# Second attention of a transformer kernel: stacks of 24 to 32 rows in separate 32-row strips of the PE array, and the exponential's factor from a register

## The chip, the cores and the metric

The kernel runs on 1 core of one Trainium2 chip, in one launch. The metric is the device time in microseconds (us). Engines as the profile names them: PE (TensorE, matmuls) with PEld (its weight loads), DVE (VectorE), ACT (ScalarE), POOL (GpSimd) and SP (SyncE, which here only issues DMAs).

## The reference, cut to what matters

Six layers follow each other on 2048 tokens of 128 features: a mixture of experts, the first attention, the same experts again, a second mixture of experts, the second attention, and those experts again. The two attentions are full softmax attentions; the batches and lengths written in the reference's setup do not hold, x has the shape (1, 2048, 128). The second attention, on which the change bears most, is:

```
qkv = (x @ Wqkv).reshape(b, l, 3, H, DH)          # H = 16 heads, DH = 8, l = 2048
q, k, v = (qkv[:, :, 0], qkv[:, :, 1], qkv[:, :, 2])
q = q * cos + rotate_half(q) * sin
k = k * cos + rotate_half(k) * sin
scores = jnp.einsum('bqhd,bkhd->bhqk', q, k) * scale
attn = jax.nn.softmax(scores, axis=-1)
out = jnp.einsum('bhqk,bkhd->bqhd', attn, v)
```

The first attention has 8 heads of 32 features.

## The kernel before

Both attentions go through `scores_phase` (line 160), with the names a1s_... in the first and a2s_... in the second. A head has 2048 x 2048 scores. Each of q and k is split into two fp16 parts, and a score is the sum of products of parts, `sh.terms` of line 92: three terms in the first attention (3 x 32 = 96 rows of contraction), four in the second (4 x 8 = 32 rows). The parts lie above each other in stacks in SBUF: mq and mk for the maxima, sq and sk for the scores. Both kinds of stack are 96 rows high in both attentions (`ROW_MAX`); in the second one the rows 32 to 95 are zeros, set by DVE at lines 486 to 493. Rows 96 and 97 of sq and sk carry the row maximum in two fp16 parts and a constant, so that the score matmul gives score minus maximum at once.

Three kinds of work run beside each other, one head apart:

- **Maximum.** A turn "m" is two matmuls (line 361) of a 128-query tile against 2 x 512 keys into one of two slots of ps_m, and one DVE reduction of the 1024 columns (line 498). A head has 32 such turns. When they are done, DVE splits the maxima, a turn "t" transposes them on PE (line 368), DVE copies them (line 516), and SP sends them to DRAM and back into rows 96 and 97 of sq (lines 289 and 291).
- **Scores and exponential.** A head of the second attention has 64 chunks, 128 keys by 512 queries. Chunk q is one matmul (line 384) into bank q modulo 3 of ps_s, and waits until the exponential of chunk q-3 has left that bank. ACT then takes exp(scale x score) into probs (line 464); the scale is a [128,1] column in SBUF, all_score_scale.
- **Probabilities times v.** Four chunks make a step (two in the first attention). After the chunks of step s PE multiplies the probabilities of step s-1 with v (line 397), in 4 column groups of 32 at once; in fp32 each is two instructions, so x8 a step. A head has 16 steps.

The order on PE is written out by hand in `step` and `round_turns`: a chunk, then a turn, and so on. In the second attention the usual step is: chunk, m, chunk, m, chunk, chunk, probabilities times v. In round 10 of a head the turn t stands after the third chunk; in round 15 a turn "x", four fp32 transposes of the head's output (line 375), stands after the first. DVE reads x at lines 524 and 528; ACT copies the output out of ps_o before it (line 470). PE, DVE and ACT take their work strictly in this order, so a turn that waits for DVE holds back all that PE has behind it. The first head's 32 maxima and 12 turns of the second head's run ahead of all scores. Heads run in a hardware loop of two each; the last two are written out.

SP's order is: at the start the stacks; then for each head the next head's score stack, the max stack of the head after that, and the maximum rows of the next.

Of the kernel before, what the change touches and what calls it, by code (L numbers as in the profile page):

```python
# [77 lines left out]
class AttnShape:  # L78


    def __init__(self, heads, hd, units):
        self.H, self.HD = heads, hd
        self.R = heads * hd
        self.RH = self.R // P
        self.U = units
        self.G = NC4 // units
        self.W = P // self.G
        self.STEPS = units * NT
        self.CH = self.STEPS * self.G
        self.MPS = 32 // self.STEPS  # L90

        self.terms = [(0, 0), (0, 1), (1, 0)] + ([(1, 1)] if hd * 4 <= 96 else [])
        self.ROW_MAX = 96
        self.SUM_MAX = 2.0 ** 15
# [65 lines left out]
def scores_phase(nc, prefix, sh, parts_q, parts_k, max_dram, v_all, attn_tok, ident, ident_h, exp_scale):  # L160
# [11 lines left out]
    with ExitStack() as ctx:  # L172
        sc = Scope(nc, ctx, prefix)
        ROW_MAX = sh.ROW_MAX
        TERM_ROWS = len(sh.terms) * HD
        LOAD = 2 * 16 * len(sh.terms)
# [18 lines left out]
        mcleared = sc.sem("mcleared")  # L195
        scleared = sc.sem("scleared")
# [75 lines left out]
        @block.sync  # L272
        def _(sp):
            def load(stack_q, stack_k, h, sem):
                for r, (a, b) in enumerate(sh.terms):
                    rows = slice(r * HD, (r + 1) * HD)
                    sp.dma_start(stack_q[rows, :], parts_q[a, bass.ds(h * HD, HD), :]).then_inc(sem, 16)
                    sp.dma_start(stack_k[rows, :], parts_k[b, bass.ds(h * HD, HD), :]).then_inc(sem, 16)

            def load_max_stack(h, par):  # L280
                load(mq[par], mk[par], h, mstack_in[par])

            def load_score_stack(h, par):
                load(sq[par], sk[par], h, sstack_in[par])
# [12 lines left out]
            if TERM_ROWS < ROW_MAX:  # L297
                sp.wait_ge(scleared, 1)
            load_score_stack(0, 0)
            if TERM_ROWS < ROW_MAX:  # L300
                sp.wait_ge(mcleared, 2)
            load_max_stack(1, 1)
            if TERM_ROWS < ROW_MAX:

                sp.wait_ge(scleared, 2)
            load_max_rows(0, 0)

            def one(h, par, kind, loads):
                if kind != "last":

                    sp.wait_ge(s_done, h * CH + 1)
                    load_score_stack(h + 1, 1 - par)
                if kind == "loop":

                    sp.wait_ge(m_done, turn_base(h) + 1)
                    load_max_stack(h + 2, par)
                if kind != "last":
                    load_max_rows(h + 1, 1 - par)

            run_rounds(sp, one)  # L320

        @block.gpsimd
        def _(pool):
            for i in range(2):

                pool.memset(sk[i][ROW_MAX:ROW_MAX + 2, :], -sh.SUM_MAX).then_inc(own_step, 1)
                pool.wait_ge(own_step, 2 * i + 1)
                pool.memset(vh[i][:, :, HD:], 0.0).then_inc(own_step, 1)
                pool.wait_ge(own_step, 2 * i + 2)
# [18 lines left out]
        def _(pe):  # L348
            def turn(number, slot, kind, what, h, par, loads):

                pe.wait_ge(m_used, number + 1)
                if kind == "m":
                    ahead, c = what
                    of = (par + ahead) % 2
                    if c == 0:

                        pe.wait_ge(mstack_in[of], loads(ahead) * LOAD)
# [20 lines left out]
            def score_chunk(h, par, q):  # L378
# [5 lines left out]
                pe.matmul(ps_s[:, q % SBANKS, :], sk[par][0:ROW_MAX + 2, kt * P:(kt + 1) * P],  # L384
                          sq[par][0:ROW_MAX + 2, col:col + BANK], start=True, stop=True).then_inc(s_done, 1)
# [15 lines left out]
            def step(h, par, s, between, before, loads_of):  # L401

                if s == 0:

                    pe.wait_ge(sstack_in[par], loads_of * LOAD)
                    pe.wait_ge(maxrow_in[par], loads_of * 16)
# [47 lines left out]
        def _(act):  # L454
            act.sem_inc(exp_done, SBANKS)
            act.sem_inc(o_copied, 1)

            def exps(h, s):
                for q in range(s * G, (s + 1) * G):
                    act.wait_ge(s_done, h * CH + (q + 1))  # L460
                    if q == s * G:
# [3 lines left out]
                                   scale=exp_scale).then_inc(exp_done, 1)  # L465
# [19 lines left out]
        def _(dve):  # L485
            if TERM_ROWS < ROW_MAX:
                for i in range(2):
                    for stack in (mq[i], mk[i]):
                        last = dve.memset(stack[0:ROW_MAX, :].bitcast(U32), 0)
                    last.then_inc(mcleared, 1)  # L490
                    for stack in (sq[i], sk[i]):
                        last = dve.memset(stack[0:ROW_MAX, :].bitcast(U32), 0)
                    last.then_inc(scleared, 1)
# [1588 lines left out]
```

## Time and profile before

| | us |
|---|---|
| median of 3 runs | 2396.81 |
| lowest and highest run | 2394.68, 2397.55 |
| the profiled execution's span | 2398.5 |

| engine | busy us | share |
|---|---|---|
| PE | 1918.2 | 80% |
| DVE | 1451.7 | 61% |
| ACT | 1243.6 | 52% |
| POOL | 408.9 | 17% |

The page gives no other time of the profiled execution than its span. The second attention's scores_phase runs from 1260 to 2070 us of the span, a third of the kernel; the first one's from 195 to 770. A matmul's end is modelled from its pipeline, so a PE that is shown busy is not PE at its peak; the starts of matmuls that follow each other tell its pace. The granted clock (PEclk) is a share of 2.4 GHz: 1.00 is 2.4 GHz and 0.50 is 1.2 GHz.

### The profile page before, as it was taken

Reading aid. Unit: us, or ns where it says so; the run is one execution under the profiler, and the core shown is the slowest. Engines: PE = TensorE matmul, PEld = TensorE weight load, DVE = VectorE, ACT = ScalarE, POOL = GpSimd, SP = SyncE. Lnnn points to the kernel's source line nnn. Section 1 sums busy time; section 2 is a strip of 40 time slices with the busy share of each in tenths; the row PEclk is TensorE's granted clock in tenths of the full one; section 3 lists DMA queues with packets and bytes.
Section 4 is the critical chain, followed back from the end, with each engine's and each line's share of the span. In section 5 each row is a group of like instructions: output and inputs, shape, how many; then the busy total and the mean of one; then the engine's idle time right before and its main releaser. Section 6 shows DMA issues by size and latency. Waiting matters only on the chain. (4 is left out here: it accounts for less than half of the span.)

```text
span 2398.5 us, 35111 instructions
## 1 busy us (share of the span) xinstructions
PE 1918.2 (80%) x10194; PEld 855.7 (36%) x10196; DVE 1451.7 (61%) x2554; ACT 1243.6 (52%) x2198; POOL 408.9 (17%) x480
## 2 busy tenths in 40 slices
PE   3977999999999593776347999999999999747730
PEld 3951222222223592376221232233233322325730
DVE  5447665666641545744369788888888885283522
ACT  1441566666676241132110888888888889612310
POOL 1221000000000222276540000000000000007736
PEclk9986899999999795888665999999999999878965
DMA  4122111111000114047320000000000000003642
GB/s 171 36 65 75 27 27 27 27 27 27 14 1 21 35 32 145 14 141 130 104 68 14 15 13 9 12 15 9 9 14 13 9 9 5 14 5 101 154 86 62
DMA packets 84427, 106.96 MB, mean 45 GB/s; under 512 B 15042, under 2 KB 65474, under 8 KB 83571
## 3 DMA queue, kind: packets, MB, share of 16 engines
q1 hardware_dynamic: 71538, 79.69, 10.7%
q0 software_dynamic: 12800, 26.24, 5.9%
q8 instruction: 37, 0.61, 0.1%
q14 instruction: 52, 0.42, 0.1%
HBM read 65.84 MB, written 27.46 MB: 39 GB/s over the span
## 5 line engine op out<-in xcount | busy, mean ns | idle before, releaser
L464 ACT ACTIVATE a2s_probs<-a2s_ps_s,all_score_scale 128x512 f32<-128x512 f32 x1024 | 638.7, 685 | 159.6 <-PE a2s_ps_s L384 156.6
L498 DVE TENSOR_REDUCE a2s_half_max<-a2s_ps_m 128x1 f32<-128x1024 f32 x512 | 602.7, 1219 | 120.3 <-PE a2s_ps_m L361 120.3
L464 ACT ACTIVATE a1s_probs<-a1s_ps_s,all_score_scale 128x512 f32<-128x512 f32 x512 | 325.9, 684 | 223.1 <-PE a1s_ps_s L384 216.8
L498 DVE TENSOR_REDUCE a1s_half_max<-a1s_ps_m 128x1 f32<-128x1024 f32 x256 | 311.4, 1223 | 168.8 <-PE a1s_ps_m L361 168.0
L384 PE MATMUL a2s_ps_s<-a2s_sq,a2s_sk 98*128 98x512 f16 x1024 | 353.1, 384 | 8.8 <-ACT a2s_probs L464 6.8
L361 PE MATMUL a2s_ps_m<-a2s_mk,a2s_mq 96*128 96x512 f16 x1024 | 324.3, 400 | 20.6 <-DMA a2s_mk<-parts_k 13.4
L397 PE MATMUL a1s_ps_o<-a1s_probs,a1s_vh 128*64 128x512 f32 x1024 | 279.3, 624 | 0.6 <-ACT a1s_o_sb L470 0.2
L397 PE MATMUL a2s_ps_o<-a2s_probs,a2s_vh 128*32 128x512 f32 x2048 | 273.6, 606 | 0.3 <-ACT a2s_probs L464 0.3
L384 PEld LDWEIGHTS a2s_ps_s<-a2s_sq,a2s_sk 98*128 98x128 f16 x1024 | 97.2, 96 | 322.1 <-ACT a2s_probs L464 239.0
L384 PE MATMUL a1s_ps_s<-a1s_sq,a1s_sk 98*128 98x512 f16 x512 | 192.7, 389 | 3.7 <-ACT a1s_probs L464 3.7
L361 PE MATMUL a1s_ps_m<-a1s_mk,a1s_mq 96*128 96x512 f16 x512 | 170.8, 419 | 15.0 <-DMA a1s_mk<-parts_k 8.5
L361 PEld LDWEIGHTS a2s_ps_m<-a2s_mk,a2s_mq 96*128 96x128 f16 x1024 | 96.9, 99 | 144.9 <-DVE a2s_half_max L498 43.5
L384 PEld LDWEIGHTS a1s_ps_s<-a1s_sq,a1s_sk 98*128 98x128 f16 x512 | 46.5, 96 | 239.6 <-ACT a1s_probs L464 209.7
L334 POOL COPY a2s_vh<-a_v_all 128x128 f32 (+1 forms) x16 | 4.6, 292 | 714.2 <-PE a2s_ps_o L397 714.1
L1238 POOL DMA_INDIRECT m4g_x_places<-xn_rows,all_token_at x96 | 91.6, 954 | 65.3 <-DVE all_token_at L1305 32.6
L1238 POOL DMA_INDIRECT m3g_x_places<-xn_rows,all_token_at x96 | 91.7, 955 | 64.8 <-DVE all_token_at L1305 32.6
L397 PEld LDWEIGHTS a1s_ps_o<-a1s_probs,a1s_vh 128*64 128x64 f32 x1024 | 51.0, 135 | 108.6 <-issue 82.1
L334 POOL COPY a1s_vh<-a_v_all 128x512 f32 (+1 forms) x8 | 4.8, 611 | 441.1 <-PE a1s_ps_o L397 441.1
L397 PEld LDWEIGHTS a2s_ps_o<-a2s_probs,a2s_vh 128*32 128x32 f32 x2048 | 40.3, 108 | 102.1 <-ACT a2s_probs L464 89.0
L361 PEld LDWEIGHTS a1s_ps_m<-a1s_mk,a1s_mq 96*128 96x128 f16 x512 | 48.4, 101 | 75.2 <-DVE a1s_half_max L498 39.3
L619 POOL DMA_INDIRECT a2q_got<-y_by_expert,all_place x64 | 61.1, 955 | 47.4 <-POOLq L54 28.2
L619 POOL DMA_INDIRECT fin_got<-y_by_expert,all_place x64 | 60.4, 943 | 50.2 <-PEq L1926 31.0
(487 smaller groups left out, 2268.0 us busy)
## 6 DMA issues: line engine op xcount, KB each, us to landing
all_experts<-in_L_experts SPq DMA_DIRECT2D x1, 6144.0 KB, 20.3
m3g_x_in<-m3g_x_places SPq DMA_DIRECT2D x24, 256.0 KB
y_by_expert<-m3e_y SPq DMA_DIRECT2D x24, 256.0 KB, 3.6
m4g_x_in<-m4g_x_places SPq DMA_DIRECT2D x24, 256.0 KB, 3.2
y_by_expert<-m4e_y SPq DMA_DIRECT2D x24, 256.0 KB
all_experts<-in_L_w SPq DMA_DIRECT2D x1, 4104.0 KB
xn_rows<-all_xn SPq DMA_DIRECT2D x4, 1024.0 KB, 5.1
a1s_mq<-parts_q SPq DMA_DIRECT2D x24, 128.0 KB, 2.8
```

Source lines behind the costliest of these rows:

```text
L334: pool.tensor_copy(vh[par][:, :, 0:HD], v_all[:, :, bass.ds(h * HD, HD)]).then_inc(v_in, 1)
L361: last = pe.matmul(ps_m[:, slot, b * BANK:(b + 1) * BANK], mq[of][0:ROW_MAX, t * P:(t + 1) * P], mk[of][0:ROW_MAX, col:col + BANK], start= ...
L384: pe.matmul(ps_s[:, q % SBANKS, :], sk[par][0:ROW_MAX + 2, kt * P:(kt + 1) * P], sq[par][0:ROW_MAX + 2, col:col + BANK], start=True, stop= ...
L397: last = pe.matmul(ps_o[g * W:(g + 1) * W, :], vh[par][:, kt, :], probs[:, (s * G + g) % SLOTS, :], start=(kt == 0), stop=(kt == NT - 1))
L464: act.activation(probs[:, q % SLOTS, :], ps_s[:, q % SBANKS, :], ACT.Exp, scale=exp_scale).then_inc(exp_done, 1)
L498: dve.reduce_max(half_max[:, of, c // 2, c % 2:c % 2 + 1], ps_m[:, slot, :], AX.X).then_inc(m_used, 1)
L619: pool.indirect_dma_start(self.got[:, n % self.RING, :], None, self.y_dram, bass.IndirectOffsetOnAxis(ap=self.place[:, k, t:t + 1], axis=0))\
L1238: pool.indirect_dma_start(rows, None, self.xn_dram, bass.IndirectOffsetOnAxis(ap=self.token_at[:, t:t + 1], axis=0))\
```

## The change

In the second attention (`sh.tiled`) the stacks are made as short as they can be and are laid twice, in 32-row strips that start at different partitions. The score stacks drop the term (1, 1), hold 3 x 8 = 24 rows and the two rows of the maximum (26 in all), and lie at partitions 0 and 96; even chunks use the first copy, odd ones the second. The max stacks keep four terms, 32 rows, and lie at 32 and 64; the first matmul of a turn uses one copy, the second the other. So all four strips of the PE array are in use. The zeros are no longer needed, and DVE's 8 memsets go; POOL fills the strips of sk with the constant, 4 x 32 rows where it was 2 x 2 rows. SP sends each part twice. The first attention keeps its stacks and places. In both attentions ACT loads the scale into a register once and each exponential takes it from there.

```diff
-        self.terms = [(0, 0), (0, 1), (1, 0)] + ([(1, 1)] if hd * 4 <= 96 else [])
-        self.ROW_MAX = 96
+        self.terms = [(0, 0), (0, 1), (1, 0)]
+        self.tiled = hd * 4 <= 32
+        if self.tiled:
+            self.max_terms = self.terms + [(1, 1)]
+            self.max_at = (32, 64)
+            self.score_at = (0, 96)
+        else:
+            self.max_terms = self.terms
+            self.max_at = (0, 0)
+            self.score_at = (0, 0)
+        self.MAX_K = len(self.max_terms) * hd
+        self.SCORE_K = len(self.terms) * hd
...
+            def load(stack_q, stack_k, h, sem, terms, places):
+                for at in places:
+                    for r, (a, b) in enumerate(terms):
+                        rows = slice(at + r * HD, at + (r + 1) * HD)
...
-                sp.dma_start(sq[par][ROW_MAX:ROW_MAX + 2, :],
-                             max_dram.rearrange("(a t) n -> a (t n)", a=2)).then_inc(maxrow_in[par], 16)
-
-            if TERM_ROWS < ROW_MAX:
-                sp.wait_ge(mcleared, 1)
+                for at in score_places:
+                    sp.dma_start(sq[par][at + SCORE_K:at + SCORE_K + 2, :],
+                                 max_dram.rearrange("(a t) n -> a (t n)", a=2)).then_inc(maxrow_in[par], 16)
+
             load_max_stack(0, 0)
-            if TERM_ROWS < ROW_MAX:
-                sp.wait_ge(scleared, 1)
+            sp.wait_ge(shift_set, 2 * len(score_places))
             load_score_stack(0, 0)
...
+                        rows = slice(sh.max_at[b], sh.max_at[b] + MAX_K)
                         last = pe.matmul(ps_m[:, slot, b * BANK:(b + 1) * BANK],
-                                         mq[of][0:ROW_MAX, t * P:(t + 1) * P],
-                                         mk[of][0:ROW_MAX, col:col + BANK], start=True, stop=True)
+                                         mq[of][rows, t * P:(t + 1) * P],
+                                         mk[of][rows, col:col + BANK], start=True, stop=True)
...
-                pe.matmul(ps_s[:, q % SBANKS, :], sk[par][0:ROW_MAX + 2, kt * P:(kt + 1) * P],
-                          sq[par][0:ROW_MAX + 2, col:col + BANK], start=True, stop=True).then_inc(s_done, 1)
+                rows = slice(sh.score_at[g % 2], sh.score_at[g % 2] + SCORE_K + 2)
+                pe.matmul(ps_s[:, q % SBANKS, :], sk[par][rows, kt * P:(kt + 1) * P],
+                          sq[par][rows, col:col + BANK], start=True, stop=True).then_inc(s_done, 1)
...
+            scale = act.alloc_register(f"{prefix}_exp_scale")
+            act.reg_load(scale, exp_scale[0:1, 0:1].bitcast(I32))
...
-                                   scale=exp_scale).then_inc(exp_done, 1)
+                                   scale=scale).then_inc(exp_done, 1)
```

The order of the matmuls on PE and of the work of DVE in the steps stays; SP's and POOL's change. This is SP's queue at the head of the loop over heads in the second attention, before: the score stack of the next head (sq, sk), 8 DMAs, ahead of the max stack.

```order
236 L277 DMA a2s_sq<-parts_q 8x2048
237 L278 DMA a2s_sk<-parts_k 8x2048
238 L277 DMA a2s_sq<-parts_q 8x2048
239 L278 ISA
240 L278 DMA a2s_sk<-parts_k 8x2048
241 L277 DMA a2s_sq<-parts_q 8x2048
242 L278 DMA a2s_sk<-parts_k 8x2048
243 L277 DMA a2s_sq<-parts_q 8x2048
244 L278 DMA a2s_sk<-parts_k 8x2048
```

And the same place after the change.

```order
258 L289 DMA a2s_sq<-parts_q 8x2048
259 L290 ISA
260 L290 DMA a2s_sk<-parts_k 8x2048
261 L289 DMA a2s_sq<-parts_q 8x2048
262 L290 DMA a2s_sk<-parts_k 8x2048
263 L289 DMA a2s_sq<-parts_q 8x2048
264 L290 DMA a2s_sk<-parts_k 8x2048
265 L289 DMA a2s_sq<-parts_q 8x2048
266 L290 DMA a2s_sk<-parts_k 8x2048
267 L289 DMA a2s_sq<-parts_q 8x2048
268 L290 DMA a2s_sk<-parts_k 8x2048
```

It is now 12 DMAs (of which the first two stand ahead of the piece); the max stack behind it has 16 in place of 8, and the maximum rows come back in 2 in place of 1: 31 DMAs a head where there were 18.

POOL's queue at the start of the second attention's scores_phase, before (sk is the score stack of k, vh the values of a head):

```order
97 L326 MEMSET a2s_sk 2x2048
98 L328 MEMSET a2s_vh 128x16x24
99 L330 MEMSET a2s_vh 128x16
100 L326 MEMSET a2s_sk 2x2048
101 L328 MEMSET a2s_vh 128x16x24
102 L330 MEMSET a2s_vh 128x16
103 L334 COPY a2s_vh<-a_v_all 128x16x8 x2
```

And after:

```order
96 L332 MEMSET a2s_sk 32x2048 x4
97 L335 MEMSET a2s_vh 128x16x24
98 L337 MEMSET a2s_vh 128x16
99 L335 MEMSET a2s_vh 128x16x24
100 L337 MEMSET a2s_vh 128x16
101 L341 COPY a2s_vh<-a_v_all 128x16x8 x2
```

All fills of sk stand ahead now, and SP waits for them (shift_set) ahead of the first score stack.

## Rows read from the trace of the kernel before

**Rows 1.** Groups by line, 1330 to 2040 us: busy, mean ns, idle before.

```profile
L464 ACT ACTIVATE a2s_probs<-a2s_ps_s,all_score_scale 128x512 f32<-128x512 f32 x969 | 605.6, 684 | 97.7 <-PE a2s_ps_s L384 95.3
L498 DVE TENSOR_REDUCE a2s_half_max<-a2s_ps_m 128x1 f32<-128x1024 f32 x468 | 550.9, 1219 | 119.3 <-PE a2s_ps_m L361 119.3
```

**Rows 2.** Timeline of one step: start us, us, engine, line, operation [idle before, releaser].

```profile
1537.90 0.39 PE L384 MATMUL a2s_ps_s<-a2s_sq,a2s_sk 98*128 98x512 f16 x1
...
1538.12 0.60 PE L361 MATMUL a2s_ps_m<-a2s_mk,a2s_mq 96*128 96x512 f16 x2
...
1538.40 2.49 ACT L464 ACTIVATE a2s_probs<-a2s_ps_s,all_score_scale 128x512 f32<-128x512 f32 x4 [0.35 <-PE a2s_ps_s L384]
1538.76 2.35 DVE L498 TENSOR_REDUCE a2s_half_max<-a2s_ps_m 128x1 f32<-128x1024 f32 x2 [0.48 <-PE a2s_ps_m L361]
...
1539.21 0.60 PE L384 MATMUL a2s_ps_s<-a2s_sq,a2s_sk 98*128 98x512 f16 x2
...
1539.74 1.07 PE L397 MATMUL a2s_ps_o<-a2s_probs,a2s_vh 128*32 128x512 f32 x8
...
1540.73 0.39 PE L384 MATMUL a2s_ps_s<-a2s_sq,a2s_sk 98*128 98x512 f16 x1
```

**Rows 3.** The turn t by its line, one a head: first and last start.

```profile
L368 PE MATMUL a2s_ps_m<-all_ident_h,a2s_max_parts x15: 215/224/225, 1360.1 to 2018.9; 128*32 128x128 f16 x15
```

**Rows 4.** Timeline of a step with the turn t.

```profile
1546.41 0.39 PE L384 MATMUL a2s_ps_s<-a2s_sq,a2s_sk 98*128 98x512 f16 x1
...
1548.69 0.23 PE L368 MATMUL a2s_ps_m<-all_ident_h,a2s_max_parts 128*32 128x128 f16 x1 [0.59 <-DVE a2s_half_max L498]
...
1550.16 0.39 PE L384 MATMUL a2s_ps_s<-a2s_sq,a2s_sk 98*128 98x512 f16 x1
```

**Rows 5.** Timeline of the last head, which has no maxima beside it.

```profile
2047.68 0.39 PE L384 MATMUL a2s_ps_s<-a2s_sq,a2s_sk 98*128 98x512 f16 x1 [0.35 <-ACT a2s_probs L464]
...
2048.00 1.06 PE L397 MATMUL a2s_ps_o<-a2s_probs,a2s_vh 128*32 128x512 f32 x8
...
2049.00 0.82 PE L384 MATMUL a2s_ps_s<-a2s_sq,a2s_sk 98*128 98x512 f16 x3
...
2050.17 0.39 PE L384 MATMUL a2s_ps_s<-a2s_sq,a2s_sk 98*128 98x512 f16 x1 [0.35 <-ACT a2s_probs L464]
```

**Rows 6.** Groups by line on ACT: an activation without a scale from SBUF.

```profile
L1560 ACT ACTIVATE m4e_act_gate<-m4e_ps_g 128x512 f32<-128x512 f32 x24 | 14.4, 599 | 28.2 <-PE m4e_ps_u L1520 28.2
```

**Rows 7.** Timeline of the phase's start, up to SP's first load.

```profile
1260.22 0.91 DVE L489 MEMSET a2s_mq<- 96x1024 uint32 x1 [2.86 <-PEq L1934]
...
1262.24 0.32 SPq L277 DMA_DIRECT2D a2s_mq<-parts_q  x1
```

**Rows 8.** Timeline of DVE: the first head's 32 maxima, which follow without a gap.

```profile
1268.59 37.66 DVE L498 TENSOR_REDUCE a2s_half_max<-a2s_ps_m 128x1 f32<-128x1024 f32 x32
```

**Rows 9.** Timeline of the first steps of scores, where the clock is low.

```profile
1324.83 1.94 PE L397 MATMUL a2s_ps_o<-a2s_probs,a2s_vh 128*32 128x512 f32 x8
...
1326.70 1.15 PE L384 MATMUL a2s_ps_s<-a2s_sq,a2s_sk 98*128 98x512 f16 x3
...
1327.42 5.05 ACT L464 ACTIVATE a2s_probs<-a2s_ps_s,all_score_scale 128x512 f32<-128x512 f32 x8 [1.45 <-PE a2s_ps_s L384]
```

**Rows 10.** Stretches: PE, PEld, DVE, ACT, POOL busy, PEclk, DMA share, GB/s.

```profile
1302.00:1305.00 3.00, 2.69 (x6) 0.26 (x4) 3.00 (x3) 0.00 (x0) 0.00 (x0) 0.50 0.00 0
...
2046.00:2049.00 3.00, 2.65 (x21) 0.47 (x13) 0.00 (x0) 2.93 (x6) 0.00 (x0) 1.00 0.00 0
```

**Rows 11.** Timeline of PE in the first attention: a hole between two heads.

```profile
385.25 0.57 PE L384 MATMUL a1s_ps_s<-a1s_sq,a1s_sk 98*128 98x512 f16 x1 [1.82 <-ACT a1s_probs L464]
```

**Rows 12.** The same stretch view behind that hole.

```profile
385.00:389.00 4.00, 3.75 (x9) 0.86 (x10) 1.22 (x1) 1.92 (x4) 0.00 (x0) 0.57 0.00 0
```

**Rows 13.** Timeline of a usual step of the first attention: two chunk starts a period apart.

```profile
376.65 0.39 PE L384 MATMUL a1s_ps_s<-a1s_sq,a1s_sk 98*128 98x512 f16 x1
...
378.63 0.39 PE L384 MATMUL a1s_ps_s<-a1s_sq,a1s_sk 98*128 98x512 f16 x1
```

More of the change, by code:

```diff
@@ L173, in scores_phase @@
         sc = Scope(nc, ctx, prefix)
-        ROW_MAX = sh.ROW_MAX
-        TERM_ROWS = len(sh.terms) * HD
-        LOAD = 2 * 16 * len(sh.terms)
+        SCORE_K, MAX_K = sh.SCORE_K, sh.MAX_K
+        max_places, score_places = sorted(set(sh.max_at)), sorted(set(sh.score_at))
+        MAX_LOAD = 2 * 16 * len(sh.max_terms) * len(max_places)
+        SCORE_LOAD = 2 * 16 * len(sh.terms) * len(score_places)
+        ROWS_LOAD = 16 * len(score_places)
         mq = [sc.sb(f"mq{i}", [P, N], FP16) for i in range(2)]
@@ L192, in scores_phase @@
         ps_o = sc.ps("ps_o", [P, BANK])
-        mcleared = sc.sem("mcleared")
-        scleared = sc.sem("scleared")
+        shift_set = sc.sem("shift_set")
         ones_set = sc.sem("ones_set")
@@ L273, in _ @@
         def _(sp):
[L274 to L278, printed above, removed]
+            def load(stack_q, stack_k, h, sem, terms, places):
+                for at in places:
+                    for r, (a, b) in enumerate(terms):
+                        rows = slice(at + r * HD, at + (r + 1) * HD)
+                        sp.dma_start(stack_q[rows, :], parts_q[a, bass.ds(h * HD, HD), :]).then_inc(sem, 16)
+                        sp.dma_start(stack_k[rows, :], parts_k[b, bass.ds(h * HD, HD), :]).then_inc(sem, 16)
             def load_max_stack(h, par):
-                load(mq[par], mk[par], h, mstack_in[par])
+                load(mq[par], mk[par], h, mstack_in[par], sh.max_terms, max_places)
             def load_score_stack(h, par):
-                load(sq[par], sk[par], h, sstack_in[par])
+                load(sq[par], sk[par], h, sstack_in[par], sh.terms, score_places)
             def load_max_rows(h, par):
@@ L290, in load_max_rows @@
                 sp.wait_ge(maxrow_out, (h + 1) * 16)
-                sp.dma_start(sq[par][ROW_MAX:ROW_MAX + 2, :],
-                             max_dram.rearrange("(a t) n -> a (t n)", a=2)).then_inc(maxrow_in[par], 16)
-            if TERM_ROWS < ROW_MAX:
-                sp.wait_ge(mcleared, 1)
+                for at in score_places:
+                    sp.dma_start(sq[par][at + SCORE_K:at + SCORE_K + 2, :],
+                                 max_dram.rearrange("(a t) n -> a (t n)", a=2)).then_inc(maxrow_in[par], 16)
             load_max_stack(0, 0)
-            if TERM_ROWS < ROW_MAX:
-                sp.wait_ge(scleared, 1)
+            sp.wait_ge(shift_set, 2 * len(score_places))
             load_score_stack(0, 0)
-            if TERM_ROWS < ROW_MAX:
-                sp.wait_ge(mcleared, 2)
             load_max_stack(1, 1)
-            if TERM_ROWS < ROW_MAX:
-                sp.wait_ge(scleared, 2)
             load_max_rows(0, 0)
@@ L324, in _ @@
             for i in range(2):
-                pool.memset(sk[i][ROW_MAX:ROW_MAX + 2, :], -sh.SUM_MAX).then_inc(own_step, 1)
-                pool.wait_ge(own_step, 2 * i + 1)
+                for n, at in enumerate(score_places):
+                    shift = slice(at, at + 32) if sh.tiled else slice(SCORE_K, SCORE_K + 2)
+                    pool.memset(sk[i][shift, :], -sh.SUM_MAX).then_inc(shift_set, 1)
+                    pool.wait_ge(shift_set, i * len(score_places) + n + 1)
+            for i in range(2):
                 pool.memset(vh[i][:, :, HD:], 0.0).then_inc(own_step, 1)
-                pool.wait_ge(own_step, 2 * i + 2)
+                pool.wait_ge(own_step, i + 1)
                 pool.memset(vh[i][:, :, HD:HD + 1], 1.0).then_inc(ones_set, 1)
@@ L355, in turn @@
                     if c == 0:
-                        pe.wait_ge(mstack_in[of], loads(ahead) * LOAD)
+                        pe.wait_ge(mstack_in[of], loads(ahead) * MAX_LOAD)
                     t, half = c // 2, c % 2
@@ L403, in step @@
                 if s == 0:
-                    pe.wait_ge(sstack_in[par], loads_of * LOAD)
-                    pe.wait_ge(maxrow_in[par], loads_of * 16)
+                    pe.wait_ge(sstack_in[par], loads_of * SCORE_LOAD)
+                    pe.wait_ge(maxrow_in[par], loads_of * ROWS_LOAD)
                 between = list(between)
@@ L485, in _ @@
         def _(dve):
[L486 to L493, printed above, removed]
             dve.sem_inc(m_used, 2)
```

## The prediction, made before the changed kernel ran

> **What bounds the kernel now.** I read first the groups by line in the second attention's stretch [rows 1]: ACT's exponentials and DVE's reductions are the longest work, yet both wait for PE, ACT 97.7 us and DVE 119.3 us, and always for matmuls. So PE is late there. Then one step on the timeline [rows 2]. A step starts at 1537.90 with a chunk, the first matmul of the turn behind it starts at 1538.12, so 0.22 us a matmul of 512 columns; the last two chunks start at 1539.21, the probabilities times v at 1539.74, and the next step at 1540.73. That is 2.83 us, eight matmuls one behind the other (1.84 us with the drain) and 0.99 us of probabilities times v, without a hole. Meanwhile ACT is idle 0.35 us and DVE 0.48 us.
>
> The turn t comes once a head, so its first and last start give the head: (2018.9 - 1360.1) / 14 = 47.06 us [rows 3]. The step with t takes 1550.16 - 1546.41 = 3.75 us [rows 4], of which PE waits 0.59 us for DVE. With 14 usual steps (39.6 us) and this one, 3.7 us is left for the step with the turn x.
>
> The last head has no maxima beside it, and shows what is next [rows 5]. There the fourth chunk starts at 2047.68, the product with v at 2048.00 (0.32 us later), the next first chunk at 2049.00 (0.99 us), and the next fourth chunk at 2050.17: a period of 2.49 us with holes on PE. The fourth chunk waits for the exponential of the first one (the ring of three banks), whose matmul stands behind the product with v. So this is a **chain of latencies**: chunk to exponential about 0.45 us, exponential 0.685 us, to the fourth chunk 0.04 us, then 0.32 and 0.99 us. No engine is full in it, and the ring sets it, not the row strips.
>
> **The change, part by part.**
>
> *Row strips.* Chunk and turn now lie in the strips 0 | 32, 64 | 96. In a usual step PE meets chunk, two maxima, chunk (four strips), then two maxima and a chunk, and then the fourth chunk, which waits for the chain. Seven matmuls have to start within the 1.17 us that the chain leaves between the first chunk and the fourth (2.49 - 0.32 - 0.99 = 1.18), where they now take 7 x 0.22 = 1.54 us. No row of this trace shows matmuls in different row strips. From below: none overlaps, and the step stays at 2.83 us. From above: all overlap, and their time is zero. The nearest row is the product with v, eight instructions of 512 columns in 0.99 us on four column groups [rows 2], against 1.76 us or more one by one (8 x 0.22, if an fp32 instruction took no longer than an fp16 one); a saving of a quarter is enough here. I take it that they fit, and the step falls to the next bound.
>
> *The next bounds.* The chain: 2.49 us with today's exponential [rows 5]. DVE: 32 reductions without a gap in 37.66 us [rows 8], 1.177 us each, 2.35 us a step. The two are close, but in different places of the step, and the second turn's slot is free at about 0.5 us, before the fourth chunk. I see no sum of the two.
>
> *Factor from a register.* No row shows an activation with a register as scale. It can cost what the column costs, 685 ns, or more (a row for more does not exist; I allow no more than 0.09 us, the mirror of the gain), or as little as an activation of the same shape that reads no scale from SBUF, 599 ns [rows 1, 6]. I take 599, since the operand from SBUF is what goes. The chain becomes 2.49 - 0.086 = 2.40 us, just over DVE's 2.35. ACT itself has slack either way.
>
> *The two odd steps.* In the step with t, t needs the slot of the first turn, so DVE must have read it: first maximum at 0.5 to 0.86 us after the first chunk (0.86 in [rows 2], 1538.76 - 1537.90, with the matmuls in a row), read by 1.7 to 2.0, then t and the fourth chunk 0.16, 0.32 and 0.99: 3.17 to 3.5, I take 3.35 us. The step with x keeps its four fp32 transposes on all rows: 2.40 and what x adds now, 3.7 - 2.83 = 0.85: 3.25 us. The copy of the head's output on ACT delays one exponential in the chain by about 0.3 us that was hidden while PE was late.
>
> *A head:* 14 x 2.40 + 3.35 + 3.25 + 0.3 = 40.5 us against 47.06, 6.56 us less. DVE's reductions alone are 37.7 us of a head [rows 8], so 2.8 us are left in it for DVE's small operations and waits.
>
> *The sum.* 14 heads x 6.56 = 91.8 us. The written-out head before the last has 10 usual steps with maxima: 10 x 0.43 = 4.3. 19 steps without maxima follow (6 of that head and 13 of the last): 19 x 0.086 = 1.6.
>
> *The start.* DVE's memsets go; SP's first load waited for two of them, from 1260.22 to 1262.24 [rows 7], 2.0 us. But a max stack is now 16 DMAs instead of 8 ahead of the first matmul, at 0.32 us each: 8 x 0.32 = 2.6 us. Between -1 and +1; I take 0. POOL's longer fills and SP's longer score stacks lie under the first head's 37.66 us of maxima. There maxima are DVE's pace [rows 8] and stay so; the first eight exponentials are shorter, 1 us. SP's 31 DMAs a head at 0.32 us are 10 us of 40; the second row DMA behind a turn t adds 0.3 us to a trip that has two and a half steps.
>
> *First attention.* Its usual step takes 1.98 us [rows 13], two chunks, one turn and the product with v; its stacks stay 96 and 98 rows high at partition 0. PE has no hole in it and ACT waits. The shorter exponential hides there: 0, at most 1 us at the head's ends.
>
> Together 91.8 + 4.3 + 1.6 + 1 = 98.7 us. The profiled execution spans 2398.5 us, 1.7 above the median; 2396.8 - 98.7 = **2298 us**.
>
> **A rule weighed.** Around the product with v PE drains already, 0.32 us from the last chunk's start to it, of which 0.22 are that chunk's columns, and 0.11 behind it: it takes 0.99 us at the full clock and 1.87 at half, so 0.88 are its columns [rows 5, 9]. The chain has both in it. The Trainium skill, in TensorEngine Tiling (Array Packing), Key Properties, says that changing the tiling mode, and not just the tile, drains TensorE. By the row nothing is added in a usual step, since strips replace a full-height mode there; by the rule t and x, full-height work amid strips, would each bring two drains more; at 0.11 us that is 4 x 0.11 = 0.44 us a head, 7 us in all, and 2305 us.
>
> **Rivals.**
> 1. *The strips don't overlap.* Then PE stays packed at 2.83 us, and only the end and the start gain: 2396.8 - 2.6 = 2394 us. For it: no row shows the overlap, and the order of waits on PE is unchanged. Against it: the product with v overlaps in column groups. 7%.
> 2. *The clock falls, and PE becomes the bound again.* PE will be less busy. Before, in the first head's maxima, PE is shown busy 2.69 of 3.00 us, with waits between the turns, and the granted clock stays 0.50 (1.2 GHz) [rows 10]. At that level the product with v takes 1326.70 - 1324.83 = 1.87 us and chunk to exponential 0.72 us [rows 9]; the fourth chunk streams 0.21 us longer. The chain is then 0.72 + 0.60 + 0.04 + 0.53 + 1.87 = 3.76 us. If it held through 234 steps with maxima and 19 without: 234 x 0.93 + 19 x 1.27 = 242 us more, about 2637 us. A low step loses 0.93 us and a fast one gains 0.43, so it turns slower once a third of the steps (0.43 / 1.36) run at 1.2 GHz. Against it: in the last head, with holes on PE (2.65 of 3.00 us), the clock is 1.00 [rows 10], and a step at 1.2 GHz would itself keep PE nearly full, as in rows 9, after which the clock rose. 7%.
> 3. *The clock dips at t and x only.* In the first attention a hole of 1.82 us [rows 11] was followed by 0.57 over four microseconds [rows 12]. The step with t will have a hole of about 0.9 us. A dip of 3.4 us (4 us at a mean of 0.57) makes 0.9 steps in place of 1.4, and half a step is 1.2 us; at 30 such steps 36 us: 2334 us. 9%.
> 4. *The register saves nothing.* The step is 2.49 us: 253 x 0.086 = 22 us more, 2320 us, inside the first case's range.
>
> **How the numbers follow.** That the step falls to the chain or to DVE's pace, with the clock held: 75%, with a range of its own from 2282 us (every step at DVE's 2.35 us and shorter waits at t and x, about 1.1 us less a head) to 2335 (the register saves nothing, and the seven matmuls fit only just, 0.06 us a step late). Rival 3 has 9%, most of it under 2345. Rival 1 has 7%, rival 2 7%, and 2% stays for a cause that I don't see. The range 2282 to 2345 holds about 80%. A measurement of this kernel can tell 0.2%, 4.8 us. Rival 1 is within that. So faster 0.84, same 0.08, slower 0.08.
>
> **What would show it.** Right: turns t 40 to 41 us apart; in a usual step a second turn and a chunk that start within 0.1 us of each other; 2.40 us from first chunk to first chunk, and the fourth chunk released by ACT; the exponential at 599 ns; DVE's wait for maxima down from 119 us to under 30; PEclk 1.00 throughout. Wrong: matmuls of different strips 0.22 us apart (rival 1), PEclk of 0.50 behind t (rivals 2 and 3), the exponential at 685 ns (rival 4). If PE waits for a maximum row or a stack from DMA at a head's start, I underestimated SP's 31 DMAs.

## The result, and the profile after

The changed kernel is slower: 2560.56 us median of 4 runs (2519.88 to 2571.51) against 2396.08 us. The ratio is 1.059, 95% interval [1.052, 1.066], taken from the two faster runs (2519.88 and 2553.31 us), since the other two lie over 1.5% above the fastest; over all four it is 1.069. The prediction of 2298 us had the wrong sign. The profiled run took 2567.81 us, span 2565.2 us.

The page's slices and its costliest groups of the second attention (busy, mean ns, idle before and what ended it), after:

```profile
PE   4977999999995927752479889889889899846830
PEclk9985999999997959886655775575655755568975
...
L501 DVE TENSOR_REDUCE a2s_half_max<-a2s_ps_m 128x1 f32<-128x1024 f32 x512 | 600.9, 1218 | 257.4 <-PE a2s_ps_m L369 252.4
L475 ACT ACTIVATE a2s_probs<-a2s_ps_s 128x512 f32<-128x512 f32 x1024 | 532.3, 603 | 421.0 <-PE a2s_ps_s L393 421.0
L393 PE MATMUL a2s_ps_s<-a2s_sq,a2s_sk 26*128 26x512 f16 x1024 | 395.0, 562 | 71.2 <-ACT a2s_probs L475 71.1
L406 PE MATMUL a2s_ps_o<-a2s_probs,a2s_vh 128*32 128x512 f32 x2048 | 447.8, 964 | 0.0
```

The exponential is down from 684 ns [rows 1] to 603 ns. But ACT and DVE wait for PE more than ever, and the mean of one instruction of the product with v is 964 ns: the clock. In the second attention (slices 21 to 35 of 40) PEclk reads 5, 6 and 7. The same as stretches (PE, PEld, DVE, ACT, POOL busy, PEclk, DMA share, GB/s), after:

```profile
1360.00:1420.00 60.00, 54.24 (x256) 7.59 (x252) 36.35 (x36) 32.05 (x62) 0.29 (x1) 0.50 0.07 17
1420.00:1480.00 60.00, 51.65 (x314) 10.32 (x311) 46.78 (x49) 40.69 (x79) 0.29 (x1) 0.76 0.08 16
1480.00:1540.00 60.00, 53.25 (x306) 10.46 (x306) 44.95 (x44) 40.24 (x78) 0.59 (x2) 0.73 0.10 22
1540.00:1600.00 60.00, 53.91 (x255) 7.24 (x257) 38.11 (x38) 33.10 (x65) 0.29 (x1) 0.50 0.08 16
```

Before, the clock rose at 1327 us, behind the first product with v [rows 9], and was 1.00 in each of these stretches. Now it is at 1.2 GHz for most of the stage. Two steps on the timeline (start, us, engine, line, operation [idle before, releaser]); the first is at the low clock:

```profile
1400.18 0.60 PE L393 MATMUL a2s_ps_s<-a2s_sq,a2s_sk 26*128 26x512 f16 x1
1400.19 0.61 PE L369 MATMUL a2s_ps_m<-a2s_mk,a2s_mq 32*128 32x512 f16 x2
...
1400.91 2.06 ACT L475 ACTIVATE a2s_probs<-a2s_ps_s 128x512 f32<-128x512 f32 x4 [1.71 <-PE a2s_ps_s L393]
...
1401.56 0.60 PE L393 MATMUL a2s_ps_s<-a2s_sq,a2s_sk 26*128 26x512 f16 x1 [0.34 <-ACT a2s_probs L475]
...
1402.09 1.94 PE L406 MATMUL a2s_ps_o<-a2s_probs,a2s_vh 128*32 128x512 f32 x8
...
1403.96 0.60 PE L393 MATMUL a2s_ps_s<-a2s_sq,a2s_sk 26*128 26x512 f16 x1
```

It lasts 3.78 us: 0.73 to the exponential, 0.65 to the fourth chunk, 0.53 to the product with v, 1.87 for that. The second is at the full clock, with the turn t behind it:

```profile
1517.29 0.38 PE L393 MATMUL a2s_ps_s<-a2s_sq,a2s_sk 26*128 26x512 f16 x1
1517.29 0.39 PE L369 MATMUL a2s_ps_m<-a2s_mk,a2s_mq 32*128 32x512 f16 x2
...
1517.30 0.39 PE L393 MATMUL a2s_ps_s<-a2s_sq,a2s_sk 26*128 26x512 f16 x1
...
1517.80 2.06 ACT L475 ACTIVATE a2s_probs<-a2s_ps_s 128x512 f32<-128x512 f32 x4 [0.41 <-PE a2s_ps_s L393]
...
1518.45 0.39 PE L393 MATMUL a2s_ps_s<-a2s_sq,a2s_sk 26*128 26x512 f16 x1 [0.28 <-ACT a2s_probs L475]
...
1519.76 0.38 PE L393 MATMUL a2s_ps_s<-a2s_sq,a2s_sk 26*128 26x512 f16 x1
...
1520.66 2.35 DVE L501 TENSOR_REDUCE a2s_half_max<-a2s_ps_m 128x1 f32<-128x1024 f32 x2
...
1522.02 0.22 PE L376 MATMUL a2s_ps_m<-all_ident_h,a2s_max_parts 128*32 128x128 f16 x1 [1.38 <-DVE a2s_half_max L501]
...
1522.49 1.39 PE L406 MATMUL a2s_ps_o<-a2s_probs,a2s_vh 128*32 128x512 f32 x8
...
1523.81 0.60 PE L393 MATMUL a2s_ps_s<-a2s_sq,a2s_sk 26*128 26x512 f16 x1
```

The strips do overlap: chunk, two maxima and chunk start within 0.01 us, where before they stood 0.22 us apart [rows 2], and the step is 2.47 us against 2.83. But t waits 1.38 us for DVE, against 0.59 [rows 4], and behind it the clock falls: the product with v at 1522.49 already takes 1.39 us. The stretches around it, after:

```profile
1518.00:1520.00 2.00, 1.72 (x16) 0.35 (x13) 2.00 (x2) 1.86 (x4) 0.00 (x0) 1.00 0.00 0
1520.00:1522.00 2.00, 0.63 (x7) 0.18 (x3) 1.90 (x6) 1.57 (x3) 0.00 (x0) 1.00 0.00 0
1522.00:1524.00 2.00, 1.98 (x14) 0.47 (x17) 1.14 (x2) 0.60 (x1) 0.00 (x0) 0.77 0.00 1
1524.00:1526.00 2.00, 1.66 (x12) 0.30 (x9) 1.50 (x2) 1.46 (x4) 0.00 (x0) 0.50 0.04 11
```

In this run it comes back only behind a turn x, whose four fp32 transposes use all rows of the array. Timeline of that turn, then the stretches behind it:

```profile
1443.12 1.11 PE L383 MATMUL a2s_ps_m<-all_ident,a2s_o_sb 128*128 128x128 f32 x4
```

```profile
1442.00:1444.00 2.00, 2.00 (x9) 0.81 (x5) 0.00 (x0) 0.60 (x1) 0.00 (x0) 0.50 0.00 0
1444.00:1446.00 2.00, 1.64 (x17) 0.45 (x15) 1.50 (x3) 1.22 (x3) 0.00 (x0) 0.85 0.00 0
```

Four more rises, near 1496, 1670, 1844 and 2018 us, also follow an x (at 1490.36, 1664.44, 1838.54 and 2012.64). All five end at the next t, 26 to 30 us after the rise. Behind most x none came, as behind that at 1601.94; the low stretches between are 21 to 148 us long. The turn t by its line, after:

```profile
L376 PE MATMUL a2s_ps_m<-all_ident_h,a2s_max_parts x15: 224/282/288, 1362.4 to 2166.1; 128*32 128x128 f16 x15
```

A head is (2166.1 - 1362.4) / 14 = 57.4 us, against 47.06 [rows 3]. These 14 heads carry 144.9 us of the 166.7 by which the span grew. From the last t to the last transpose it is 73.6 us against 50.1, 23.5 more. The rest (+2.3 ahead, -4.0 behind) is small.

### The profile page after: what moved, and what is told of

It reads as the page before. It is cut to its first block and busy times, and to the rows that moved or that the text cites. A ratio compares the mean times of both kernels' runs of the same rounds, so it can differ in the third digit from the quotient of the medians.

```text
span 2565.2 us, 35489 instructions
## 1 busy us (share of the span) xinstructions
PE 1992.5 (78%) x10194; PEld 760.5 (30%) x10196; DVE 1444.4 (56%) x2546; ACT 1107.6 (43%) x2198; POOL 413.2 (16%) x482
## 5 line engine op out<-in xcount | busy, mean ns | idle before, releaser
L475 ACT ACTIVATE a2s_probs<-a2s_ps_s 128x512 f32<-128x512 f32 x1024 | 532.3, 603 | 421.0 <-PE a2s_ps_s L393 421.0
L393 PE MATMUL a2s_ps_s<-a2s_sq,a2s_sk 26*128 26x512 f16 x1024 | 395.0, 562 | 71.2 <-ACT a2s_probs L475 71.1
L406 PE MATMUL a2s_ps_o<-a2s_probs,a2s_vh 128*32 128x512 f32 x2048 | 447.8, 964 | 0.0
L475 ACT ACTIVATE a1s_probs<-a1s_ps_s 128x512 f32<-128x512 f32 x512 | 294.5, 597 | 246.9 <-PE a1s_ps_s L393 239.1
L369 PE MATMUL a2s_ps_m<-a2s_mk,a2s_mq 32*128 32x512 f16 x1024 | 256.8, 567 | 42.7 <-DVE a2s_half_max L501 23.3
L393 PEld LDWEIGHTS a2s_ps_s<-a2s_sq,a2s_sk 26*128 26x128 f16 x1024 | 61.9, 99 | 632.3 <-ACT a2s_probs L475 592.4
L406 PEld LDWEIGHTS a2s_ps_o<-a2s_probs,a2s_vh 128*32 128x32 f32 x2048 | 49.1, 133 | 100.9 <-ACT a2s_probs L475 86.5
```

Source lines behind the costliest of these rows:

```text
L369: last = pe.matmul(ps_m[:, slot, b * BANK:(b + 1) * BANK], mq[of][rows, t * P:(t + 1) * P], mk[of][rows, col:col + BANK], start=True, stop ...
L393: pe.matmul(ps_s[:, q % SBANKS, :], sk[par][rows, kt * P:(kt + 1) * P], sq[par][rows, col:col + BANK], start=True, stop=True).then_inc(s_d ...
L406: last = pe.matmul(ps_o[g * W:(g + 1) * W, :], vh[par][:, kt, :], probs[:, (s * G + g) % SLOTS, :], start=(kt == 0), stop=(kt == NT - 1))
L475: act.activation(probs[:, q % SLOTS, :], ps_s[:, q % SBANKS, :], ACT.Exp, scale=scale).then_inc(exp_done, 1)
```

## The experiments

Two theories. **Rows:** the granted clock answers to how much of the array works, so the shortened stacks let it go; the 64 zero rows that each max stack had before had kept it up. **Busy time:** the clock answers to how long PE streams, whatever the rows, so the holes on PE let it go. Against both stands the plain account without a clock: the register or the strips are slow by themselves. Ratios are to the kernel before on the same chip, with the 95% interval.

**The register alone**, in the kernel before:

```diff
+            scale = act.alloc_register(f"{prefix}_exp_scale")
+            act.reg_load(scale, exp_scale[0:1, 0:1].bitcast(I32))
...
-                                   scale=exp_scale).then_inc(exp_done, 1)
+                                   scale=scale).then_inc(exp_done, 1)
```

> The kernel before with one part of the change alone: the exponential's factor from a register; the stacks stay 96 rows high. Theory A (the changed kernel is slow only because TensorE runs at 1.2 GHz): this part has nothing to do with it. The exponential falls from 685 to about 603 ns (the mean in the changed kernel), PE stays packed at 2.83 us a step, the granted clock stays 1.00, and only the steps without maxima get shorter: 19 x 0.08 us and 1 us at the start, 2394 us. Rival (the register form itself costs time, by a wait at each exponential): the step grows beyond 2.83 us, over 2400 us.

Measured: 2392.91 us, 0.9974 [0.9964, 0.9984]. Groups of the page:

```profile
L466 ACT ACTIVATE a2s_probs<-a2s_ps_s 128x512 f32<-128x512 f32 x1024 | 574.2, 597 | 216.0 <-PE a2s_ps_s L384 203.1
```

The register does save 0.09 us an exponential, and PE, late as before, leaves it unused: 6 us in all. It is not what costs.

**The strips alone**, the changed kernel with the factor's column back:

```diff
-                                   scale=scale).then_inc(exp_done, 1)
+                                   scale=exp_scale).then_inc(exp_done, 1)
```

> The other part of the change alone: the strips, with the exponential's factor from the column in SBUF as before (685 ns). The strips alone bring the low clock: about 2560 us, and since each step of the chain holds one exponential, 0.08 us a step more than the changed kernel, 253 x 0.08 = 20 us: about 2580 us. If instead the register has a share in the clock's fall (shorter exponentials, more idle PE), the clock is higher here and the time lower than 2540 us.

Measured: 2596.17 us, 1.0843 [1.0801, 1.0885], mean clock of the run 0.749. The strips carry the whole loss; on top of them the register is worth 36 us (medians of 2596 and 2561, not measured side by side).

**One strip**: the changed kernel, its short stacks at partition 0, so that nothing overlaps:

```diff
-            self.max_at = (32, 64)
-            self.score_at = (0, 96)
+            self.max_at = (0, 0)
+            self.score_at = (0, 0)
```

> The changed kernel, but with both copies of the strips laid at partition 0, so that no two matmuls can overlap; 26 and 32 rows as in the changed kernel, half the loads. Two readings of why the clock fell. B (what counts is for how much of the time TensorE streams columns): eight matmuls one behind the other fill the step again, 2.83 us, the clock is 1.00, about 2394 us. C (what counts is how many rows of the array work): with 26 to 32 rows in place of 96 to 98 the clock stays at 0.50 and the step is 8 x 0.43 + 0.1 + 1.87 = 5.4 us, 253 x 2.57 = 650 us more, about 3050 us.

Measured: 2953.35 us, 1.2309 [1.2284, 1.2334]. The order on PE is that of the register-alone kernel, one matmul behind the other; what differs there is their height, 26 and 32 rows for 98 and 96. One stretch of each, one strip first, then the register alone:

```profile
1600.00:1640.00 40.00, 40.00 (x124) 8.76 (x121) 18.82 (x16) 17.29 (x31) 0.00 (x0) 0.50 0.00 0
```

```profile
1600.00:1640.00 40.00, 39.40 (x225) 11.87 (x223) 33.59 (x34) 31.39 (x56) 0.30 (x1) 1.00 0.05 13
```

PE is busy without a hole, and the clock stays at 1.2 GHz through the stage (1262 to 2652 us) but for 34 us. Those began behind an x (at 2024.67) and ended at the next turn t, which waited only 0.59 us:

```profile
2059.02 0.23 PE L376 MATMUL a2s_ps_m<-all_ident_h,a2s_max_parts 128*32 128x128 f16 x1 [0.59 <-DVE a2s_half_max L501]
```

The kernel before waits as long at each t [rows 4] and keeps its clock. That is against busy time as the whole cause.

**One strip, filled up to 96 rows**, with nothing that adds to a product. In the max stacks and in sq the added rows are zeros. In sk they hold the constant that POOL fills in, and meet the zeros of sq. Order, waits and columns on PE are those of the last kernel; DVE's clearing of the stacks at the start comes in again:

```diff
+        self.max_rows_used = 96 if self.tiled else self.MAX_K
+        self.score_rows_used = 96 if self.tiled else self.SCORE_K + 2
...
-                        rows = slice(sh.max_at[b], sh.max_at[b] + MAX_K)
+                        rows = slice(sh.max_at[b], sh.max_at[b] + sh.max_rows_used)
...
-                rows = slice(sh.score_at[g % 2], sh.score_at[g % 2] + SCORE_K + 2)
+                rows = slice(sh.score_at[g % 2], sh.score_at[g % 2] + sh.score_rows_used)
...
+                    last = dve.memset(stack[:, :].bitcast(U32), 0)
```

> The kernel in which all chunks stand at partition 0 and run one behind the other (e3_one_strip), with one difference: each stack is filled up with zero rows to 96, and its matmuls run over 96 rows in place of 26 and 32. Order, waits, columns and products are the same. If what holds the granted clock is only how much of the time PE streams columns, nothing changes: 0.50 through the second attention and about 2950 us. If rows of the array count even where they hold zeros, the clock is back at 1.00 there and the time is that of the kernel before with the register scale, 2390 to 2400 us.

Measured: 2387.49 us, 0.9962 [0.9948, 0.9976]. The same stretch:

```profile
1600.00:1640.00 40.00, 39.38 (x224) 12.25 (x226) 33.66 (x33) 31.68 (x57) 0.29 (x1) 1.00 0.04 11
```

566 us less by rows that add nothing to any product (the two kernels ran on different chips, each with the kernel before beside it: ratios 1.2309 and 0.9962). Rows count, even where they hold zeros in one operand or in both.

**Every max matmul twice**, in the changed kernel (each turn is written a second time with the same values):

```diff
-                    for b in range(2):
+                    for b in (0, 1, 0, 1) if sh.tiled else (0, 1):
```

> The changed kernel with every maximum matmul of the second attention issued twice, in the same strip and to the same bank (the second writes what the first wrote); 1024 matmuls more. By reading B, the holes of PE are filled: at 1.2 GHz a step then streams for 1.77 + 4 x 0.43 + 0.43 = 3.9 of about 4.1 us, so the clock rises soon and stays mostly up; at 2.4 GHz the four pairs take 0.88 us of the 1.17 us that the chain leaves, and the step stays near 2.47 us. Then about 2320 us, with more matmuls. With the turn t still holding PE up for 1.4 us the clock may still dip there. By reading C little changes: 32 rows more per step, the clock stays low, 2560 us or more.

Measured: 2354.97 us, 0.9808 [0.979, 0.9826]. 1024 matmuls more in the second attention make the kernel 206 us faster. The clock is up from 1336 us, with seven dips of 3 to 4 us, each behind a turn t; behind the other t's, which wait as long (1.24 us), there is none. It falls at 1960, when the maxima end. This is near what the theory of busy time forecast (about 2320 us); the theory of rows, as I had put it, said 2560 us or more. So neither holds alone: with the height left at 32 rows, more time at work on the array holds the clock too.

**The turn t later**, in the changed kernel: behind the first chunk of round 11, not between the third and the fourth chunk of round 10, so that DVE has read the slot:

```diff
+                if sh.tiled and with_next and r * sh.MPS == MCH - AHEAD + 2:
+                    out.append((r, "t", None))
...
-                        if with_next and c == MCH - AHEAD + 1:
+                        if not sh.tiled and with_next and c == MCH - AHEAD + 1:
```

> The changed kernel with the turn t of the second attention's loop moved from behind the third chunk of round 10 to behind the first chunk of round 11, where the slot that it needs has long been read. If the clock falls because PE waits 1.4 us ahead of t, it falls no more once it has risen: it rises at some time in the first 200 us of the stage as in the changed kernel and then stays at 1.00, about 2380 to 2450 us. If the falls have another cause, or if the wait only moves to another turn, the clock goes up and down as before: 2520 to 2570 us.

Measured: 2335.95 us (2329.10 to 2361.26), 0.9755 [0.9687, 0.9823]. The same stretch as above:

```profile
1600.00:1640.00 40.00, 34.78 (x257) 9.22 (x253) 37.55 (x38) 32.96 (x64) 0.29 (x1) 1.00 0.11 24
```

The clock, once up (at 1373), now stays up for 570 us, with PE shown *less* busy than in the kernel of one strip (34.78 against 40.00 us): in a usual step, several strips work at a time and the product with v on all rows comes oftener. So it was PE's wait at t that let it fall. Here it rose at 1373 without an x, 4 us behind a t that did not wait (at 1369.21; t's matmul, too, is 128 rows high); the first x came at 1380.72. It falls 2 us behind the last maxima. At the end of the maxima the step shows the chain as it was forecast. Timeline:

```profile
1929.07 0.38 PE L395 MATMUL a2s_ps_s<-a2s_sq,a2s_sk 26*128 26x512 f16 x1
1929.07 0.39 PE L371 MATMUL a2s_ps_m<-a2s_mk,a2s_mq 32*128 32x512 f16 x2
...
1929.49 2.06 ACT L477 ACTIVATE a2s_probs<-a2s_ps_s 128x512 f32<-128x512 f32 x4 [0.32 <-PE a2s_ps_s L395]
...
1930.14 0.38 PE L395 MATMUL a2s_ps_s<-a2s_sq,a2s_sk 26*128 26x512 f16 x1 [0.20 <-ACT a2s_probs L477]
1930.46 1.07 PE L408 MATMUL a2s_ps_o<-a2s_probs,a2s_vh 128*32 128x512 f32 x8
1931.45 0.39 PE L395 MATMUL a2s_ps_s<-a2s_sq,a2s_sk 26*128 26x512 f16 x1
```

2.38 us, with 0.42 us from chunk to exponential; elsewhere it is 2.47.

**Both** (t later and maxima twice):

> Maxima doubled and the turn t moved, both at once. Doubling brought the clock up early (some 10 us into the steps) but left short falls behind most t; moving t took the falls away, but the clock rose only after some 60 us. If the two do separate things, they add: clock up from about 1336 us to the last maximum, 2336 - 15 = 2320 us. If the doubled maxima lengthen the step with t or x more than they bring, 2335 to 2350 us, no better than the turn t moved alone.

Measured: 2333.70 us, 0.9731 [0.9717, 0.9745]; the clock is up from 1330 to 1938. Little beyond t alone; what is left at 1.2 GHz is the stage's two ends.

**Idle pairs at the end.** t later, and in the steps without maxima two extra pairs of max matmuls, whose result nobody reads:

```diff
+                    if sh.tiled and kind != "loop" and not any(at == r and k == "m" for at, k, _ in mine) \
+                            and (kind == "second last" or r + SHIFT < STEPS):
...
+                        between += [lambda n=n: filler(n)] * 2
```

> The turn t moved, and in the steps without maxima (6 of the head before the last, 13 of the last) two pairs of idle maximum matmuls a step, into a slot of ps_m that nobody reads. In the kernel with t moved the clock fell at 1940 us, a few us after the last maxima, and the 19 steps ran at 3.3 us or more. If the number of working rows decides, the idle pairs hold the clock as the real ones did: 19 x (3.3 - 2.4) = 17 us less, 2319 us, clock 1.00 to 2000 us of the span. If the clock falls there for another reason, no gain: 2336 us.

Measured: seven runs, three at 2312.1 to 2314.5 us and four at 2355 to 2419; the ratio of the first is 0.9644 [0.9628, 0.9661]. In the profiled run (2355.11 us) the clock first rises at 1497, 5 us behind a t (at 1492.06). So the end is mended (1.00 to 2025), while the start is left to chance.

**The start warmed as well**: beside the later t and the idle pairs at the end, three full-height fp32 matmuls among the last leading maxima and idle pairs in the first three steps.

```diff
+                if sh.tiled and c >= AHEAD - 3:
+                    pe.matmul(ps_o[:, :], ident[:, :], v_all[:, 0:4, :].rearrange("p t r -> p (t r)"),
+                              start=True, stop=True)
```

> As the one before, and ahead of the first steps something to raise the clock: behind each of the last three leading maxima one fp32 matmul on all 128 rows into a bank that the first product overwrites, and two idle pairs in each of the first three steps. With t moved the clock rose at 1373 us, some 55 us after the first chunk; 15 steps at 3.77 instead of 2.47 us are 19 us. If all rows at work raise it before the first head's steps and the pairs hold it, 2319 - 19 + 3 (the fp32 matmuls) = 2303 us. If it doesn't rise within the three, or falls again before the first maximum of the loop, 2320 us or above.

Measured: 2322.18 us (2319.08 to 2325.26), 0.9683 [0.9671, 0.9696]. The clock rose at 1319, fell again at 1323 and was up for the rest of the stage from 1388: even runs, but no better than the better ones above. The attempt to start it early failed.

**Idle pairs at the end and maxima twice**, with t later (the rise at 1373 us that the expectation names is that of the kernel with t later alone):

> The strips of the changed kernel with everything that held the clock: maxima doubled, t moved, idle pairs in the steps without maxima. The doubled maxima bring the clock up some 10 us into the steps every time (the kernel with the idle pairs alone rose once at 1373 us, once after 1490), the idle pairs hold it to the end: 2334 - 17 = 2317 us, with all runs within 0.3% of each other. If the spread of the kernel with idle pairs alone comes from the end and not from the start, this one spreads too.

Measured: 2311.51 us (2309.09 to 2311.88), 0.9644 [0.963, 0.9657]. With more work on the array in every usual step the five runs agree within 3 us.

**Halves in place of strips.** t later; the stacks filled up to 64 rows (as in the kernel of 96 rows: zeros, but for the constant in sk) and laid in the two halves of the array, maxima at 64 | 0 against chunks at 0 | 64, so that two matmuls overlap and not four; no idle work:

```diff
-            self.max_at = (32, 64)
-            self.score_at = (0, 96)
+            self.max_at = (64, 0)
+            self.score_at = (0, 64)
...
+        self.max_rows_used = 64 if self.tiled else self.MAX_K
+        self.score_rows_used = 64 if self.tiled else self.SCORE_K + 2
```

> A middle way between the kernel before and the changed one, with the turn t moved: each stack is padded with zeros to 64 rows (chunks at 0 and 64, maxima at 64 and 0), so two matmuls overlap instead of four, and twice the rows work in each. If rows at work decide the clock, zeros or not: a step at 1.2 GHz has 1.77 + 8 x 0.43 / 2 = 3.5 us of full-height work in 4 us, so the clock rises within the first steps; and at 2.4 GHz the usual step has 0.88 + 8 x 0.22 / 2 = 1.76 us of it, more than with t moved alone (0.88 + 8 x 0.22 x 0.23 = 1.28), the steps without maxima 1.32, so it stays up to the end. Seven matmuls two by two take 0.88 us of the 1.17 us: the step stays 2.47 us. About 2312 us, without idle matmuls. If zero rows don't count as work, the clock rises late and falls in the end as with t moved alone: 2336 us or more.

Measured: **2307.78 us** (2304.38 to 2310.85), 0.9633 [0.962, 0.9646], the fastest of all and faster than both kernels: 87 us under the kernel before. The clock is 1.00 from 1330 to the end of the stage, the last head without maxima among it. The turn t by its line:

```profile
L386 PE MATMUL a2s_ps_m<-all_ident_h,a2s_max_parts x15: 228/229/230, 1355.9 to 1933.6; 128*32 128x128 f16 x15
```

41.3 us a head.

**Halves, with t in its old place:**

> As the one before, but the turn t in its old place, with its wait of about 1.4 us on PE. If that wait alone lets the clock fall, it falls at each head and rises again soon, since twice the rows work: some 2 us a head, 2312 + 30 = 2340 us, with dips behind t. If the fall needs the wait and few rows together, the clock stays at 1.00 and t costs only its wait, 2320 us.

Measured: 2322.24 us, 0.9688 [0.9673, 0.9703]. Timeline, then the stretches:

```profile
1565.83 0.39 PE L401 MATMUL a2s_ps_s<-a2s_sq,a2s_sk 64*128 64x512 f16 x1
...
1566.90 2.36 DVE L515 TENSOR_REDUCE a2s_half_max<-a2s_ps_m 128x1 f32<-128x1024 f32 x2
...
1568.26 0.22 PE L384 MATMUL a2s_ps_m<-all_ident_h,a2s_max_parts 128*32 128x128 f16 x1 [1.25 <-DVE a2s_half_max L515]
...
1568.73 1.06 PE L414 MATMUL a2s_ps_o<-a2s_probs,a2s_vh 128*32 128x512 f32 x8
1569.73 0.39 PE L401 MATMUL a2s_ps_s<-a2s_sq,a2s_sk 64*128 64x512 f16 x1
```

```profile
1566.00:1568.00 2.00, 1.01 (x7) 0.18 (x3) 1.90 (x5) 1.57 (x3) 0.00 (x0) 1.00 0.00 0
1568.00:1570.00 2.00, 1.74 (x14) 0.50 (x16) 1.38 (x3) 0.60 (x1) 0.00 (x0) 1.00 0.00 0
```

The wait at t is nearly as long (1.25 us) and the clock stays 1.00. In these runs the wait let the clock go only together with thin stacks. By itself, with the clock held, it costs (2322.24 - 2307.78) = 14.5 us, about 1 us a head. This kernel is the changed one with the clock held, and so the nearest measure of the prediction's sum (two matmuls overlap in it, not four, and its usual step is 2.47 us as well).

## Why the prediction was wrong

- **PE late, then the chain:** right. The strips overlap, and the fourth chunk is released by ACT. The Trainium skill, TensorE: Matmul & The Clock Gate, Part 3 (Packing small matmuls), has matmuls in different row groups start some 4 ns apart; the trace agrees, with starts at most 0.01 us apart (its resolution). Rival 1, no overlap, fell.
- **The chain, 2.40 us:** 2.47 at the full clock, since chunk to exponential took 0.51 us, not 0.45; 2.38 at the end of the maxima, where it took 0.42. The term was 0.07 us a step too small. DVE reduces without a gap in both kinds of step, so what makes the 0.09 us between them stays open.
- **The register, 599 ns:** 603 measured; rival 4 fell. ScalarE: Activation LUTs of the Trainium skill, What ACT_TABLE_LOAD costs, gives 93 ns for each such pointer operand; the traces come near, with 684 - 603 = 81 ns here and 684 - 597 = 87 in the register-alone kernel.
- **The step with t, 3.35 us:** mis-sized. With the clock held it took 1569.73 - 1565.83 = 3.90 us. I let DVE start its maximum 0.5 to 0.86 us behind the first chunk, and PE start t as soon as it was read, 1.7 to 2.0 us behind. But DVE now runs without gaps in the steps ahead, and meets its three small operations besides. So its reduction began 1.07 us behind (at 1566.90 in a step begun at 1565.83), and t 2.43 us behind. The step with x took 3.37 us (1541.09 - 1537.72) where I had 3.25. So 0.98 us from the chain (14 x 0.07), 0.55 from t and 0.12 from x, less 0.1 for the copy of the output, are 1.56 us a head: 42.06 us ((1946.1 - 1357.2) / 14) against 40.5. So even with the clock held the sum came out 26 us too large: 72.9 us gained (2395.18 - 2322.24) where I had 98.7.
- **The rule weighed, drains at a change of tiling:** the rows around an x bear it out. With the halves and t in its old place, x starts 0.31 us behind its chunk and the next chunk 0.59 us behind x (1537.72, 1538.03, 1538.62); in one strip over 96 rows it is 0.23 and 0.44 us (1511.48, 1511.71, 1512.15). That is 0.23 us a head, about what two drains of 0.11 us would make. From t to the next chunk nothing is added (0.15 us, against 0.16 before), and ahead of t PE waits for DVE anyway. So about half of the rule's 0.44 us a head came.
- **The clock:** this is the step that failed, "with the clock held". Rival 2 had the effect and the low step (3.76 us; 3.78 measured), and 7%; its reason, that PE would be less busy, was not what decided. (By its own terms its time is 2396.8 + 242 = 2639 us, not 2637.) The place of the fall was that of rival 3: it begins behind t, but it is no dip of 3.4 us. By the heads' length, (57.4 - 42.06) / (16 x 1.31) = 0.73 of the steps ran at 1.2 GHz, against the third from which I had it turn slower. What I put against rival 2 was "a step at 1.2 GHz would itself keep PE nearly full, as in rows 9, after which the clock rose". PE was nearly full in such steps (54.24 of 60 us) and the clock did not rise. The chunks of rows 9 were 98 rows high and stood one behind the other; I carried over their busy time and not their height. One strip against one strip filled up to 96 rows shows that the height decides there. The other argument, the last head before at 1.00 with holes on PE [rows 10], is of the same kind: its chunks were 98 rows high. With thin chunks the last head of the kernel with t later ran at 1.2 GHz.

## What to carry to other kernels

Rows of the array that add nothing to a product were not waste here: before thin operands take the place of padded ones, ask what will hold TensorE's clock, and price the whole stage at 1.2 GHz if nothing does. Packing into two halves filled up to 64 rows, with t later, got 87 of the 99 us that I had forecast for four strips, and kept the clock. And a wait that PE can take while its matmuls are tall can tip it over once they are thin; so move such waits off PE's path in the same change.

## What the runs showed that I had not expected

- Rows that add nothing to a product hold the clock: 2953.35 us with 26 and 32 rows, 2387.49 with the same matmuls over 96, PE full in both (40.00 and 39.38 of 40 us).
- Redundant matmuls can pay for themselves: writing each maximum twice took the changed kernel from 2561 to 2355 us.
- PE's busy share does not tell the clock: 1.00 with 34.78 of 40 us busy (t later), 0.50 with 40.00 of 40 (one strip).
- From 1.2 GHz the way back in the changed kernel came behind full-height fp32 transposes (x at 1443.12, 1490.36, 1664.44, 1838.54, 2012.64), and not behind each of them (1601.94). With t later it also came behind a t (1369.21). I read this from the traces and did not test it. What decides when the clock first rises in the kernel with idle pairs only at its end (2312 or 2355 to 2419 us) stays open too.
